# Scan tiles of 16 channels by 8 states in place of 8 channels by 16 states

## The diff under test

A tile now has 16 channels times 8 states. Loads of `u` and `dt` bring 16 rows, each copied to 8 partitions that lie side by side, and each load serves two tiles, one for each half of the states. The tiles go in fours: two loads with the first half of the states, then the same two with the second. B and C have a tile for each half, with a semaphore for each. The number of tiles, and the shape of each engine's instructions, stay; the selection matrix and the rates of decay are laid out to suit.

```diff
+SPLIT = 2
+SPS = STATE // SPLIT
-CPT = P // STATE
+CPT = P // SPS
...
-        b_rows = [sb(f"b_rows{i}", [P, SEQ]) for i in range(2)]
-        c_rows = [sb(f"c_rows{i}", [P, SEQ]) for i in range(2)]
+        b_rows = [sb(f"b_rows{i}", [P, SPLIT, SEQ]) for i in range(2)]
+        c_rows = [sb(f"c_rows{i}", [P, SPLIT, SEQ]) for i in range(2)]
...
-        TILES_I = P // CPT
+        TILES_I = SPLIT * P // CPT
...
+        def load_of(n):
+            return n // (2 * SPLIT) * 2 + n % 2
+        def last_tile(m):
+            return m // 2 * 2 * SPLIT + 2 * (SPLIT - 1) + m % 2
...
-            def spread_u(n):
-                i, ch = channels(n)
-                if n >= SPREAD:
-                    sp.wait_ge(ub_done, n - SPREAD + 1)
-                sp.dma_start(u[n % SPREAD][:], scratch.u[i, ch:ch + CPT].unsqueeze(0).to_broadcast([STATE, CPT, SEQ])).then_inc(u_loaded[n % SPREAD], 16)
+            def spread_u(m):
+                i, ch = channels(m)
+                if m >= SPREAD:
+                    sp.wait_ge(ub_done, last_tile(m - SPREAD) + 1)
+                sp.dma_start(u[m % SPREAD][:], scratch.u[i, ch:ch + CPT].unsqueeze(1).to_broadcast([CPT, SPS, SEQ])).then_inc(u_loaded[m % SPREAD], 16)
...
-                for rows, at in ((b_rows, 0), (c_rows, STATE)):
-                    sp.dma_start(rows[b % 2][:], scratch.bc[HALVES * b, at:at + STATE].unsqueeze(1).to_broadcast([STATE, CPT, SEQ])
-                                 ).then_inc(bc_loaded, 16)
+                for h in range(SPLIT):
+                    for rows, at in ((b_rows, h * SPS), (c_rows, STATE + h * SPS)):
+                        sp.dma_start(rows[b % 2][:, h, :], scratch.bc[HALVES * b, at:at + SPS].unsqueeze(0).to_broadcast([CPT, SPS, SEQ])
+                                     ).then_inc(bc_loaded[h], 16)
...
-                if n + SPREAD < ALL_TILES:
-                    spread_dt(n + SPREAD)
-                    spread_u(n + SPREAD)
+                m = load_of(n)
+                if n == last_tile(m) and m + SPREAD < ALL_TILES // SPLIT:
+                    spread_dt(m + SPREAD)
+                    spread_u(m + SPREAD)
...
-                pool.tensor_tensor(state[n % RING][:], u[n % SPREAD][:], b_rows[i // HALVES % 2][:], ALU.mult).then_inc(ub_done, 1)
+                pool.tensor_tensor(state[n % RING][:], u[m % SPREAD][:], b_rows[i // HALVES % 2][:, h, :], ALU.mult).then_inc(ub_done, 1)
...
-                act.activation(decay[:], dt[n % SPREAD][:], ACT.Exp, scale=a_rates[:, col:col + 1]).then_inc(decay_done, 1)
+                act.activation(decay[:], dt[m % SPREAD][:], ACT.Exp, scale=a_rates[:, h, col:col + 1]).then_inc(decay_done, 1)
```

More of the change, by code:

```diff
@@ L233, in _ @@
                 load_rows(b)
-            rates = io["L0_attn_A_log"].rearrange("(g d) n -> n d g", d=CPT)
-            for n in range(STATE):
-                sp.dma_start(a_rates[n * CPT:(n + 1) * CPT], rates[n], allow_slow_non_contiguous=True).then_inc(a_loaded, 16)
+            rates = io["L0_attn_A_log"].rearrange("(g d) (h s) -> h s d g", d=CPT, h=SPLIT)
+            for h in range(SPLIT):
+                for s in range(SPS):
+                    sp.dma_start(a_rates[s:P:SPS, h, :], rates[h, s], allow_slow_non_contiguous=True).then_inc(a_loaded, 16)
             sp.wait_ge(zeros_set, 1)
@@ L706, in main_loop @@
         pads_set, pick_ready = sem("pads_set"), sem("pick_ready")
-        v_loaded, v_spread, bc_loaded, d_loaded = (sem(n) for n in ("v_loaded", "v_spread", "bc_loaded", "d_loaded"))
+        v_loaded, v_spread, d_loaded = (sem(n) for n in ("v_loaded", "v_spread", "d_loaded"))
+        bc_loaded = [sem(f"bc_loaded{h}") for h in range(SPLIT)]
         u_loaded, dt_loaded = ([sem(f"{n}{i}") for i in range(SPREAD)] for n in ("u_loaded", "dt_loaded"))
@@ L724, in main_loop, with channels @@
         block = ctx.enter_context(nc.Block())
-        def channels(n):
-            k = n % TPSUB
-            return n // TILES_I, n % TILES_I // TPSUB * SUB_CH + k % 2 * 32 + k // 2 * CPT
+        def load_of(n):
+            return n // (2 * SPLIT) * 2 + n % 2
+        def last_tile(m):
+            return m // 2 * 2 * SPLIT + 2 * (SPLIT - 1) + m % 2
+        def channels(m):
+            k = m % (TPSUB // SPLIT)
+            return m // (TILES_I // SPLIT), m % (TILES_I // SPLIT) // (TPSUB // SPLIT) * SUB_CH + k % 2 * 32 + k // 2 * CPT
         @block.sync
@@ L745, in stacks, with spread_dt @@
                 sp.dma_start(q_stack[g][QKROWS:QKROWS + SHIFT_PARTS], scratch.shift[:, i, g]).then_inc(stack_loaded[g], 16)
-            def spread_u(n):
-                i, ch = channels(n)
-                if n >= SPREAD:
-                    sp.wait_ge(ub_done, n - SPREAD + 1)
-                sp.dma_start(u[n % SPREAD][:], scratch.u[i, ch:ch + CPT].unsqueeze(0).to_broadcast([STATE, CPT, SEQ])).then_inc(u_loaded[n % SPREAD], 16)
[L753 to L757, removed]
+            def spread_u(m):
[3 more added lines that the diff above has]
+                sp.dma_start(u[m % SPREAD][:], scratch.u[i, ch:ch + CPT].unsqueeze(1).to_broadcast([CPT, SPS, SEQ])).then_inc(u_loaded[m % SPREAD], 16)
+            def spread_dt(m):
+                i, ch = channels(m)
+                if m >= SPREAD:
+                    sp.wait_ge(decay_done, last_tile(m - SPREAD) + 1)
+                sp.dma_start(dt[m % SPREAD][:], scratch.dt[i, ch:ch + CPT].unsqueeze(1).to_broadcast([CPT, SPS, SEQ])).then_inc(dt_loaded[m % SPREAD], 16)
             def spread_bc(b):
@@ L830, in _ @@
                     spread_v(0, 0)
-                pool.wait_ge(u_loaded[n % SPREAD], 16 * (n // SPREAD + 1))
-                if n % (HALVES * TILES_I) == 0:
-                    pool.wait_ge(bc_loaded, 32 * (i // HALVES + 1))
+                m, h = load_of(n), n // 2 % SPLIT
+                pool.wait_ge(u_loaded[m % SPREAD], 16 * (m // SPREAD + 1))
+                if n % (HALVES * TILES_I) in range(0, 2 * SPLIT, 2):
+                    pool.wait_ge(bc_loaded[h], 32 * (i // HALVES + 1))
                 if n >= RING:
                     pool.wait_ge(pair_summed, (n - RING) // 2 + 1)
-                pool.tensor_tensor(state[n % RING][:], u[n % SPREAD][:], b_rows[i // HALVES % 2][:], ALU.mult).then_inc(ub_done, 1)
+                pool.tensor_tensor(state[n % RING][:], u[m % SPREAD][:], b_rows[i // HALVES % 2][:, h, :], ALU.mult).then_inc(ub_done, 1)
                 if at == 2:
@@ L844, in decays @@
             def decays(n):
-                act.wait_ge(dt_loaded[n % SPREAD], 16 * (n // SPREAD + 1))
+                m, h = load_of(n), n // 2 % SPLIT
+                act.wait_ge(dt_loaded[m % SPREAD], 16 * (m // SPREAD + 1))
                 if n:
                     act.wait_ge(scan_done, n)
-                k = n % TPSUB
-                col = (n // TILES_I % HALVES * P + n % TILES_I // TPSUB * SUB_CH + k % 2 * 32 + k // 2 * CPT) // CPT
-                act.activation(decay[:], dt[n % SPREAD][:], ACT.Exp, scale=a_rates[:, col:col + 1]).then_inc(decay_done, 1)
+                i, ch = channels(m)
+                col = (i % HALVES * P + ch) // CPT
+                act.activation(decay[:], dt[m % SPREAD][:], ACT.Exp, scale=a_rates[:, h, col:col + 1]).then_inc(decay_done, 1)
             decays(0)
@@ L895, in sum_pair @@
                     pe.wait_ge(d_added, s)
-                at = (32 - CPT) - CPT * r
+                at = (32 - CPT) - CPT * (r // SPLIT)
                 for c in range(N_HALF):
@@ L924, in times_c @@
                 dve.wait_ge(scan_done, n + 1)
-                if n % (HALVES * TILES_I) == 0:
-                    dve.wait_ge(bc_loaded, 32 * (n // (HALVES * TILES_I) + 1))
+                half = n // 2 % SPLIT
+                if n % (HALVES * TILES_I) in range(0, 2 * SPLIT, 2):
+                    dve.wait_ge(bc_loaded[half], 32 * (n // (HALVES * TILES_I) + 1))
                 h = state[n % RING]
-                dve.tensor_tensor(h[:], h[:], c_rows[n // (HALVES * TILES_I) % 2][:], ALU.mult).then_inc(hc_done, 1)
+                dve.tensor_tensor(h[:], h[:], c_rows[n // (HALVES * TILES_I) % 2][:, half, :], ALU.mult).then_inc(hc_done, 1)
             def copy_sums(p):
@@ L947, in _ @@
             dve.memset(pick[:, first + CPT:SEL], 0.0)
-            dve.reduce_sum(pick[:, first:first + CPT], ident[:].rearrange("p (n d) -> p d n", d=CPT), AX.X).then_inc(pick_ready, 1)
+            dve.reduce_sum(pick[:, first:first + CPT], ident[:].rearrange("p (d n) -> p d n", d=CPT), AX.X).then_inc(pick_ready, 1)
             dve.wait_ge(d_loaded, 32)
@@ L1457, in _ @@
                 pool.wait_ge(ident_zero, 2)
-        a_rates = ctx.enter_context(nc.sbuf_tensor("a_rates", [P, CH // CPT], F32))
+        a_rates = ctx.enter_context(nc.sbuf_tensor("a_rates", [P, SPLIT, CH // CPT], F32))
         project(nc, io, scratch, ident, a_rates)
```

## What the kernel has to compute

```python
A = -jnp.exp(A_log)                                   # (256, 16)
def step(h, inp):
    dt_t, B_t, C_t, x_t = inp
    dA = jnp.exp(dt_t[:, :, None] * A[None])          # one decay per channel and state
    h = dA * h + (dt_t * x_t)[:, :, None] * B_t[:, None, :]
    y_t = jnp.sum(h * C_t[:, None, :], axis=-1)       # sum over the 16 states
    return (h, y_t)
_, ys = lax.scan(step, h0, ...)                       # along the 1024 positions
y = (ys + x_conv * D_param) * silu(z_branch)
```

## Baseline

| what | value |
|---|---|
| median of 3 runs | 1495.64 us (1493.35 to 1496.06) |
| the profiled execution | 1489.33 us, its span 1487.6 us |
| TensorE busy over the span | 1191.8 us (80%) |
| VectorE | 1098.8 us (74%) |
| ScalarE | 1052.8 us (71%) |
| GpSimd | 429.3 us (29%) |
| moved by DMA in all | 244.53 MB, mean 164 GB/s |
| loads of `dt` in the main loop | 128 of 512 KB, median 11.2 us from issue to landing |
| loads of `u` in the main loop | 128 of 512 KB, median 11.2 us from issue to landing |

### Profiler output for the unedited kernel

How to read it: one execution, slowest core, us unless ns; L and a number is a source line. 1 busy time by engine, 2 the same in 40 slices (tenths; PEclk the granted TensorE clock), 3 DMA queues, 4 the chain that set the end, 5 groups by cost and what they waited for, 6 DMA issues and landing times. The chain is left out here.

```text
span 1487.6 us, 19927 instructions
## 1 busy us (share of the span) xinstructions
PE 1191.8 (80%) x6200; PEld 385.5 (26%) x6201; DVE 1098.8 (74%) x1993; ACT 1052.8 (71%) x1355; POOL 429.3 (29%) x243
## 2 busy tenths in 40 slices
PE   3578399999999398988788988899888795844992
PEld 1333122222222011111111111111111113734991
DVE  6887499999999377787577877788777683861442
ACT  3667399999999299888788987888888791011230
POOL 0012200000000243454344544444553440117044
PEclk9889555555555599999899999999999997856996
DMA  5368821111111699999999999999999967302233
GB/s 159 118 224 284 265 79 43 37 35 37 43 44 22 164 255 229 240 228 224 247 218 240 233 245 247 227 236 224 242 235 225 214 170 195 111 2 80 67 92 99
DMA packets 109020, 244.53 MB, mean 164 GB/s; under 512 B 19744, under 2 KB 52064, under 8 KB 105568
## 3 DMA queue, kind: packets, MB, share of 16 engines
q1 hardware_dynamic: 101456, 236.62, 62.0%
q0 software_dynamic: 2048, 4.20, 1.0%
q10 hardware_dynamic: 5424, 2.56, 0.7%
HBM read 199.82 MB, written 43.52 MB: 164 GB/s over the span
## 5 line engine op out<-in xcount | busy, mean ns | idle before, releaser
L858 ACT ACTIVATE main_prob<-main_score 128x1024 f32<-128x1024 f32 x512 | 490.5, 1030 | 45.6 <-PE main_score L873 45.2
L836 POOL TENSOR_TENSOR main_state<-main_u,main_b_rows 128x1024 f32<-128x1024 f32 x128 | 311.4, 2433 | 391.8 <-DMA main_u<-u 391.7
L921 DVE TENSOR_TENSOR_SCAN main_state<-main_decay,main_state 128x1024 f32<-128x1024 f32 x128 | 292.3, 2284 | 154.6 <-POOL main_state L836 113.4
L873 PE MATMUL main_score<-q_stack,k_stack 96*128 96x512 bf16 x1024 | 301.7, 399 | 117.3 <-ACT main_prob L858 106.5
L661 ACT ACTIVATE max_over<-max_gap 128x512 f32<-128x512 f32 x512 | 305.3, 597 | 29.8 <-PE max_second L649 22.6
L648 PE MATMUL max_gap<-max_k_max,max_q_max 32*128 32x512 bf16 x512 | 296.6, 581 | 24.5 <-DMA max_k_max<-k_gap_parts 22.7
L669 DVE CUSTOM_DVE_ANT_0 max_over<-max_second,max_over 128x512 f32<-128x512 f32 x512 | 313.0, 686 | 4.3 <-ACT max_over L661 4.3
L649 PE MATMUL max_second<-max_k_max,max_q_max 32*128 32x512 bf16 x512 | 307.8, 602 | 0.0
L886 PE MATMUL main_head_out<-main_prob,main_v_cols 128*32 128x512 f32 x2048 | 283.0, 625 | 0.7 <-ACT main_prob L858 0.6
L928 DVE TENSOR_TENSOR main_state<-main_state,main_c_rows 128x1024 f32<-128x1024 f32 x128 | 213.7, 1670 | 3.3
L850 ACT ACTIVATE main_decay<-main_dt,a_rates 128x1024 f32<-128x1024 f32 x128 | 143.9, 1124 | 74.6 <-DVE main_state L921 51.1
(11 more groups left out here) (153 smaller groups left out, 932.9 us busy)
## 6 DMA issues: line engine op xcount, KB each, us to landing
main_dt<-dt SPq DMA_DIRECT2D x128, 512.0 KB, 11.2
main_u<-u SPq DMA_DIRECT2D x128, 512.0 KB, 11.2
k_stack<-k_parts SPq DMA_DIRECT2D x48, 192.0 KB
q_stack<-q_parts SPq DMA_DIRECT2D x16, 576.0 KB
max_q_max<-q_parts SPq DMA_DIRECT2D x32, 256.0 KB
zgate<-proj_zg SPq DMA_DIRECT2D x8, 512.0 KB, 4.5
xconv<-proj_xc SPq DMA_DIRECT2D x8, 512.0 KB, 5.1
dt<-proj_dt SPq DMA_DIRECT2D x8, 512.0 KB, 4.3
```

The lines of the kernel that those rows point to most:

```text
L836: pool.tensor_tensor(state[n % RING][:], u[n % SPREAD][:], b_rows[i // HALVES % 2][:], ALU.mult).then_inc(ub_done, 1)
L858: act.activation(prob[step % PROBS][:, x % 2 * 2:x % 2 * 2 + 2, :], score[x % 2][:], ACT.Exp, scale=SCALE).then_inc(exp_done, 1)
L873: mm = pe.matmul(score[x % 2][:, k, :], k_stack[g][:, h * SEQ + m * P:h * SEQ + (m + 1) * P], q_stack[g][:, h * SEQ + c * HALF:h * SEQ + ( ...
L921: dve.tensor_tensor_scan(h[:], decay[:], h[:], 0.0, ALU.mult, ALU.add).then_inc(scan_done, 1)
```

## Forecast, written ahead of the run

The prediction took the DMA engines to bound the main loop. It summed 65 us saved over 128 tiles less 4 for B and C, 61 off 1495.64, to 1435 us, range 1405 to 1465 in 8 cases of 10.

## Timing with the edit

Run time went down by 4.5%.

| | before | after |
|---|---|---|
| median of 4 runs | 1494.49 us (1492.51 to 1496.06) | 1423.40 us (1420.82 to 1425.35) |
| ratio, with 95% interval | | 0.955 (0.9521 to 0.9579) |
| span of the profiled execution | 1487.6 us | 1419.1 us |
| first scan to last scan, by their starts | 518.2 to 1226.3 us | 522.3 to 1158.1 us |
| moved by DMA in all | 244.53 MB | 181.60 MB |

The kernel is 71.1 us faster by these medians; the ratio puts the gain at 67 us, and its interval between 63 and 72. The last row but one says where it lies. The 127 steps from the first scan to the last took 708.1 us before and take 635.8 now: 72.3 us less, 5.576 against 5.006 us a tile. The first scan starts 4.1 us later. The difference, 68.2 us, is all but 0.3 us of the 68.5 that the span lost.

The account below looks back on a forecast made before the run.

Parts of the forecast that it names:

- The DMA engines limit the loop, and every other engine has room.: Main loop, 875 to 1005 us: DMA busy 98% at 237 GB/s, ScalarE 110.50, TensorE 111.79, VectorE 100.13 of 130 us.
- The queue has about half its work per tile.: Main loop: loads of u and dt, 512 KB each, fall from 128 to 64 apiece, about halving queue work per tile.
- The gain is read from ScalarE's waits: 0.5 us a tile, 65 us in all.: Main loop: some 48 of ScalarE's 77 us of waits go, 0.5 us a tile, 65 us over 128 tiles.
- The wait for dt: ScalarE in the main loop: its 12.6 us of waiting for dt, over some 95 tiles, was expected to go.
- the wait for the scan: ScalarE in the main loop: most of its 29.7 us of waiting for the scan was expected to go.
- About a third of the wait for scores goes.: ScalarE in the main loop: about a third of 34.7 us goes, TensorE at 4.82 us a tile being no faster.
- VectorE keeps the rest from falling, and a busier GpSimd may eat part of the gain.: Main loop: VectorE needs 4.3 us a tile with copies and gates; GpSimd may stretch the product with C, 1678 ns.
- B and C cost 4 us once, before the first scan.: Before the first scan: B and C load 1 MB more per batch, some 4 us at 237 GB/s, once.
- It could end slower, at about 1510 us, if loads into neighbouring partitions were slow.: Main loop: loads to eight neighbouring partitions at under half today's rate would keep it bound, about 1510 us; slower 0.06.

## Review

### Why the prediction was right

The main cause of the gain is that the DMA engines were the limit of the main loop and the change took 38% of the bytes of a tile away from them (1.32 to 0.82 MB). With the old tiles and buffers, and only half the positions of dt and u loaded, the loop took 635.3 us from first scan to last, against 635.8 with the change and 708.1 before; with the new tiles and every load issued twice the kernel took 1491.39 us, as long as the kernel before beside it, 1489.64.

- *The DMA engines limit the loop, and every other engine has room.* Right. From 600 to 1110 us they were busy for 0.96 of the time at 235 GB/s before, and for 0.67 at 163 GB/s after. With five buffers in place of three, at the old bytes, the loop took 707.4 us: asking earlier did not help while the queue was full.
- *The queue has about half its work per tile.* It kept more, 0.82 of 1.32 MB (62%), since 0.3 MB a tile are not loads of dt and u. This was enough: the engines now have room.
- *The gain is read from ScalarE's waits: 0.5 us a tile, 65 us in all.* Right in kind, small in size: 0.57 us a tile, 72.3 us. From 600 to 1110 us, in both kernels, ScalarE's waits fell from 0.84 to 0.27 us a tile, so by 0.57 too. The wait for dt went, as forecast; the wait for the scan fell per tile by four fifths, where "most" was forecast.
- *About a third of the wait for scores goes.* This is the term that was mis-sized. It fell from 0.37 to 0.20 us a tile, by 45% and not by a third; by our estimate from these figures, over 128 tiles, that is some 6 of the 7 us by which the gain of the loop was forecast too small. The waits of up to 1.8 us went, and 51 of at most 0.4 us stayed. The long ones belong to the lack of loads, not to TensorE's own pace: they went when half the positions were loaded in the old tiles too, and were there again (1.8 us) when the loads were doubled. Nor did TensorE's 4.82 us a tile, from which the third was argued, stay: at a granted clock of 1.00 in place of 0.95 it is busy for 4.62 us a tile, 470.16 us in 101.8 tiles.
- *VectorE keeps the rest from falling, and a busier GpSimd may eat part of the gain.* This step missed. The product with C did stretch, from 1678 to 2031 ns, but with half the positions loaded it took 1626 ns and the loop ran no faster, 635.3 against 635.8 us. VectorE waits for the decay in both (18.7 us in 20 waits after the change, 44.2 in 38 with half the positions); it has the time to spare. What stays of ScalarE's waits, 20.7 of 27.2 us, is 51 waits for scores in 102 tiles, one for each pair of tiles. The trace of the kernel after shows what stands before them (start us, us):

```profile
909.16 1.06 PE L915 MATMUL main_scan_out<-main_state,main_pick 128*32 128x512 f32 x8
...
910.16 0.60 PE L888 MATMUL main_score<-q_stack,k_stack 96*128 96x512 bf16 x2
...
910.80 1.02 ACT L873 ACTIVATE main_prob<-main_score 128x1024 f32<-128x1024 f32 x1 [0.41 <-PE main_score L888]
```

TensorE sums a pair of tiles over the states (L915) ahead of the next scores, and ScalarE waits 0.4 us for these. All but one of the 51 waits begin this way. So TensorE's sum, and not VectorE, keeps the rest; no run took it away to see what it is worth.

- *B and C cost 4 us once, before the first scan.* Right: the first scan starts 4.1 us later, at 522.3 us, and when the loads were halved in the old tiles, without a second half of B and C, at 518.1. The wait that ends last there is for a small load of D, which stands in the queue behind these loads; the first tile's product of u and B was done at 515.9 us.
- *It could end slower, at about 1510 us, if loads into neighbouring partitions were slow.* They are not: with every load issued twice, at a DMA share of 0.96, the new pattern moved 243 GB/s, the old one 235. The 1510 us come from no row: at just half the rate the loop would take as long as before, so with the 4 us for B and C some 1500.

The sum was 65 less 4, 61 us, against 71.1 measured by the medians and 67 by the ratio: most of the difference is the loop, 72.3 in place of 65.

### What to carry to other kernels

Where the DMA share of a stretch stands near 1, count the bytes of one round of the loop: here only fewer bytes helped, and with more buffers each load waited longer in the queue (20 us in place of 12). Price the saving by the waits of the engine that paces the loop, not by the largest wait in the trace: GpSimd's wait for u shrank only from 274.9 to 204.5 us, both from 600 to 1110 us, while ScalarE's waits fell from 0.84 to 0.27 us a tile. And the saving ends where that engine is full: halving the bytes of dt and u gave 4.5%, and of the 68 us between the new kernel with all loads doubled and without, halving the excess gave 56.

### What the runs showed of the hardware

The product with C and GpSimd's product exclude each other. Four lines of the timeline of the kernel after (start us, us; x2 stands for two instructions in a row):

```profile
912.83 2.36 POOL L850 TENSOR_TENSOR main_state<-main_u,main_b_rows 128x1024 f32<-128x1024 f32 x1 [4.72 <-DMA main_u<-u]
...
915.19 1.23 DVE L944 TENSOR_TENSOR main_state<-main_state,main_c_rows 128x1024 f32<-128x1024 f32 x1
...
919.77 5.66 POOL L850 TENSOR_TENSOR main_state<-main_u,main_b_rows 128x1024 f32<-128x1024 f32 x2 [4.58 <-DMA main_u<-u]
919.88 3.34 DVE L944 TENSOR_TENSOR main_state<-main_state,main_c_rows 128x1024 f32<-128x1024 f32 x1
```

At 915.19 GpSimd has just ended, and VectorE's product takes 1.23 us. At 919.88 it starts 0.11 us behind one of GpSimd, and takes 3.34 us: the 2.25 that were left of that one, and 1.09 of its own. GpSimd's next one waits in its turn, so that the two take 5.66 us and not 4.7. The Trainium skill's page "SBUF — State Buffer", section "SBUF: two separate sides", says that whichever of the two starts first holds the shared ports for its whole instruction; these lines agree. The scan, which ran beside GpSimd as well, kept to 2275 to 2293 ns in this kernel.

TensorE's clock was lower, too, while loads were missing. Three windows of the kernel before (TensorE's busy us and instructions, granted clock, DMA share, GB/s):

```profile
866.00:868.00 2.00, 0.56 (x5) 1.00 0.88 252
868.00:870.00 2.00, 2.00 (x11) 0.64 0.95 303
870.00:872.00 2.00, 2.00 (x9) 0.51 0.97 301
```

The scan that began at 862.95 us had waited 3.91 us for GpSimd, and GpSimd 11.21 us for u; ScalarE's next decay waited 1.58 us for that scan, and TensorE, waiting for ScalarE, was busy for only 0.56 of 2 us. In the next 4 us its granted clock fell from its upper level, 2.4 GHz, to the lower, 1.2 GHz. Not every such gap is followed by a fall: from 830 to 832 us it was busy for 0.64 of 2 us, and the clock stayed at 1.00. From 600 to 1110 us the mean was 0.95 before and with five buffers, 0.96 with all loads doubled, 0.99 with those of dt doubled, and 1.00 after the change and with half the positions loaded. The matmuls of the sum over the states took 665 ns in the mean before (600 to 1135 us) and 605 after. How much of the gain this made by itself was not measured.
